# Rows of x W1 gathered in the first edge stage, VectorE additions in the second, GpSimd drains behind gathers

## What was changed

In the first part, x is loaded in five pieces; four engines form x W1 (its half for x) for all nodes, and it is stored in DRAM as `y_dram`. The first edge stage gathers rows of `y_dram` in place of x. TensorE turns only the edge features, of two slots at a time, multiplies them by a block-diagonal W1 (its half for edges), and adds the gathered rows, turned by a matmul with the identity, to the same sums in PSUM. In the second edge stage VectorE adds gathered rows and edge features in SBUF (`add_rows`), in place of the two matmuls, and the sums of ten slots fit in PSUM; the addition into the table comes five slots later. GpSimd drains behind every fourth slot of the first edge stage and every eighth of the second.

```diff
@@ -95,9 +95,11 @@
     x_v = x.rearrange("(p t) c -> p t c", p=NP)
     out_v = out.rearrange("(p t) c -> p (t c)", p=NP)
     h_dram = nc.dram_tensor("h_scratch", (G, D, EG), fp32, kind="Internal").ap()
+    y_dram = nc.dram_tensor("y_scratch", (NODES, D), fp32, kind="Internal").ap()
     x1_dram = nc.dram_tensor("x1_scratch", (NODES, D), fp32, kind="Internal").ap()
     counts_dram = nc.dram_tensor("counts_scratch", (NODES,), fp32, kind="Internal").ap()
     shares_dram = nc.dram_tensor("shares_scratch", (NODES,), fp32, kind="Internal").ap()
+    y_v = y_dram.rearrange("(p t) c -> p (t c)", p=NP)
     x1_v = x1_dram.rearrange("(p t) c -> p (t c)", p=NP)
 
     def col(v):
...
@@ -248,13 +263,22 @@
                     @block.sync
                     def _(sp):
                         sp.dma_start(src_rows[:, :], src_v).then_inc(s_src, 16)
+                        for n in range(XLOADS):
+                            sp.dma_start(x_nodes[:, n * XC:(n + 1) * XC],
+                                         x_v.rearrange("p t c -> p (t c)")[:, n * XC:(n + 1) * XC]).then_inc(s_x[n], 16)
                         sp.dma_start(dst_rows[:, :], dst_v).then_inc(s_dst, 16)
                         sp.dma_start(base_in[:, :], first_v, allow_slow_non_contiguous=True).then_inc(s_first, 16)
-                        sp.dma_start(x_nodes[:, :], x_v.rearrange("p t c -> p (t c)")).then_inc(s_x, 16)
+                        for n in range(XLOADS):
+                            sp.wait_ge(y_taken, QUADS // XLOADS * (n + 1))
+                            sp.dma_start(y_v[:, n * XC:(n + 1) * XC], y_nodes[:, n * XC:(n + 1) * XC]).then_inc(y_stored, 16)
 
                     @block.scalar
                     def _(act):
-                        for to, of in ((W3_sb[:, 0, :], W3), (W3_sb[:, 1, :], W3), (W1_sb[:, :], W1),
+                        act.wait_ge(s_blocks, 1)
+                        for h in (0, D):
+                            act.dma_start(Wx[h:h + D, h:h + D], W1[0:D, :]).then_inc(s_blocks_in, 16)
+                        for to, of in ((We[0:D, 0:D], W1[D:2 * D, :]), (We[D:P, D:P], W1[D:2 * D, :]),
+                                       (W3_sb[:, 0, :], W3), (W3_sb[:, 1, :], W3),
                                        (b1c[0:D, :], col(b1)), (b1c[D:P, :], col(b1)),
                                        (g1c[0:D, :], col(g1)), (g1c[D:P, :], col(g1)),
                                        (be1c[0:D, :], col(be1)), (be1c[D:P, :], col(be1)),
...
@@ -262,6 +286,12 @@
                                        (be2c[:, :], col(be2)), (b3c[:, :], col(b3)),
                                        (eps_c[:, :], eps1.partition_broadcast(P))):
                             act.dma_start(to, of).then_inc(s_w, 16)
+                        for c in range(QUADS):
+                            act.wait_ge(x_turned, c + 1)
+                            if c >= 2:
+                                act.wait_ge(y_put, c - 1)
+                            act.activation(xT[:, c % 2, :, :].rearrange("p a n -> p (a n)"),
+                                           PS[:, 4 + c % 2, 0:2 * NP], ACT.Copy).then_inc(xT_taken, 1)
 
                     @block.gpsimd
                     def _(pool):
...
@@ -289,8 +319,34 @@
                                 pe.wait_ge(pieces_taken, q - 1)
                             turn_indices(pe, q, q, index_tiles(src_rows), pieces_put)
 
+                        def turn_x(c):
+                            if c % (QUADS // XLOADS) == 0:
+                                pe.wait_ge(s_x[c // (QUADS // XLOADS)], 16)
+                            if c >= 2:
+                                pe.wait_ge(xT_taken, c - 1)
+                            for a in range(2):
+                                last = nc.tensor.transpose(PS[:, 4 + c % 2, a * NP:(a + 1) * NP],
+                                                           x_nodes[:, (2 * c + a) * P:(2 * c + a + 1) * P],
+                                                           ident[0:NP, 0:NP])
+                            last.then_inc(x_turned, 1)
+
+                        pe.wait_ge(s_blocks_in, 32)
+                        turn_x(0)
+                        for c in range(QUADS):
+                            if c + 1 < QUADS:
+                                turn_x(c + 1)
+                            pe.wait_ge(xT_taken, c + 1)
+                            if c >= 2:
+                                pe.wait_ge(y_taken, c - 1)
+                            for a in range(2):
+                                last = nc.tensor.matmul(PS[0:NP, 6 + c % 2, a * P:(a + 1) * P], xT[:, c % 2, a, :],
+                                                        Wx[:, :], start=True, stop=True)
+                            last.then_inc(y_put, 1)
+
                     @block.vector
                     def _(dve):
+                        nc.vector.memset(Wx[:, :], 0.0)
+                        nc.vector.memset(We[:, :], 0.0).then_inc(s_blocks, 1)
                         nc.vector.memset(table[:, TABLE_POOL:], 0.0)
                         dve.wait_ge(s_src, 16)
                         for q in range(S):
...
@@ -302,6 +358,10 @@
                             take_indices(q, q, src_idx[:, 0:G * TG]).then_inc(pieces_taken, 1)
                         dve.wait_ge(pieces_taken, S)
                         nc.vector.tensor_copy(idx_flat, src_idx[:, 0:S * TG])
+                        for c in range(QUADS):
+                            dve.wait_ge(y_put, c + 1)
+                            nc.vector.tensor_copy(y_nodes[:, 2 * c * P:2 * (c + 1) * P],
+                                                  PS[0:NP, 6 + c % 2, 0:2 * P]).then_inc(y_taken, 1)
 
 
             most = sb(here, "most", [P, 1])
...
             bad = sb(here, "bad", [P, 1])
             flag_f = sb(here, "flag_f", [1, 1])
             RING = 2 * S
-            Z = sb(here, "Z", [P, RING, TG, 2 * D])
-            ZT = sb(here, "ZT", [P, 2, EG])
+            E = sb(here, "E_a", [P, S, TG, 2, D])
+            Y = sb(here, "Y_a", [P, S, TG, 2, D])
+            ET = sb(here, "ET", [P, S, EG])
...
@@ -352,26 +413,33 @@
                 @block.sync
                 def _(sp):
                     def body(k, slots):
-                        for s in range(slots):
-                            wait_at(sp, rows_done, k, BODY, s + 1 - RING)
-                            sp.dma_start(Z[:, s % RING, :, D:2 * D], edge_v[at(k, BODY, s)]).then_inc(e_loaded[s % RING], 16)
+                        for q in range(-(-slots // 2)):
+                            wait_at(sp, e_turned, k, 10, q + 1 - S)
+                            for s in range(2 * q, min(2 * q + 2, slots)):
+                                sp.dma_start(E[:, q % S, :, s % 2, :],
+                                             edge_v[at(k, BODY, s)]).then_inc(e_loaded[q % S], 16)
 
                     all_bodies(sp, body)
-                    sp.wait_ge(s_x, 16)
+                    for n in range(XLOADS):
+                        sp.wait_ge(s_x[n], 16)
 
                 @block.gpsimd
                 def _(pool):
+                    pool.wait_ge(y_stored, 16 * XLOADS)
+                    carry_wait(pool)
                     for g in range(G):
                         r = g % RING
-                        if g >= RING:
-                            pool.wait_ge(rows_done, g + 1 - RING)
+                        if g >= RING and g % 2 == 0:
+                            pool.wait_ge(dense_done, g // 2 + 1 - S)
                             carry_wait(pool)
                         for j in range(TG):
                             n = g * TG + j
                             nc.gpsimd.indirect_dma_start(
-                                out=Z[:, r, j, 0:D], out_offset=None, in_=x,
+                                out=Y[:, r // 2, j, r % 2, :], out_offset=None, in_=y_dram,
                                 in_offset=bass.IndirectOffsetOnAxis(ap=src_idx[:, n:n + 1], axis=0)
                             ).then_inc(gathered[r], 16)
+                        if g % 4 == 3:
+                            pool.drain()
 
...
@@ -396,41 +464,47 @@
                                      stop=True).then_inc(bad_sum, 1)
                     pe.wait_ge(windows_ready, 1)
 
-                    def turn_rows(k, s):
-                        r = s % RING
-                        wait_at(pe, zt_taken, k, BODY, s - 1)
-                        pe.wait_ge(e_loaded[r], at(k, 32, 16 * (s // RING) + 16))
-                        pe.wait_ge(gathered[r], at(k, 32 * TG, 16 * TG * (s // RING) + 16 * TG))
+                    def turn_edges(k, q, alone):
+                        parts = D if alone else P
+                        wait_at(pe, et_taken, k, 10, q - 1)
+                        pe.wait_ge(e_loaded[q % S], at(k, 64, 32 * (q // S) + (16 if alone else 32)))
                         for j in range(TG):
-                            last = nc.tensor.transpose(banks(2 * (s % 2), 2, P, EG)[:, j * P:(j + 1) * P],
```

(143 more changed lines are left out.)

## The computation

```python
x1 = layernorm(x + GNN_A(x, edge)),  out = layernorm(x1 + GNN_B(x1, edge))

GNN_A:  h    = concat([x[src], edge_attr]) @ W1 + b1          # 400000 x 128 @ 128 x 64
        msg  = silu(batchnorm_over_all_edges(h) * g1 + be1)
        agg  = segment_sum(msg, dst) / max(count(dst), 1)
        a    = silu(batchnorm_over_nodes(concat([x, agg]) @ W2 + b2) * g2 + be2)
GNN_B:  msg  = relu(x1[src] + edge_attr)
        agg  = segment_sum(msg, dst)
        b    = relu(((1 + eps) * x1 + agg) @ W.T + b)
```

## Baseline

| | us |
|---|---|
| median of 3 runs | 8829.65 (8826.58 to 8830.04) |
| the profiled execution | 8828.75, span 8827.0 |
| PE / PE weight load busy | 5441.5 (62%) / 3082.3 (35%) |
| DVE busy | 1861.3 (21%) |
| ACT busy | 1266.3 (14%) |
| POOL busy | 5978.8 (68%) |

### One profiled run, no edit

The page is one execution under the profiler, slowest core; times in us unless marked ns, Lnnn a source line. Parts: engine busy times, 40 slices in busy tenths (PEclk is TensorE's granted clock), DMA queues, the critical chain, the costliest instruction groups (busy, mean ns, idle before and its releaser), DMA issues. The chain is left out here.

```text
span 8827.0 us, 84087 instructions
## 1 busy us (share of the span) xinstructions
PE 5441.5 (62%) x22658; PEld 3082.3 (35%) x22658; DVE 1861.3 (21%) x4868; ACT 1266.3 (14%) x2056; POOL 5978.8 (68%) x6272
## 2 busy tenths in 40 slices
PE   4555555555555555558985666666666666666666
PEld 2222222222222222227872333333333333333333
DVE  3222222222222222227764000100010001000102
ACT  0111111111111111115664000000000000000001
POOL 7777777777777777770002777777777777777773
PEclk7555555555555555659996555555555555555555
DMA  3333333333333333335552222222222222222221
GB/s 99 80 77 79 77 79 78 79 78 79 77 79 77 79 77 79 77 72 155 169 153 69 53 52 52 53 52 52 52 53 52 52 52 53 52 52 52 53 52 32
DMA packets 800216, 638.45 MB, mean 72 GB/s; under 512 B 532452, under 2 KB 618704, under 8 KB 799369
## 3 DMA queue, kind: packets, MB, share of 16 engines
q1 hardware_dynamic: 553308, 326.50, 13.8%
q0 software_dynamic: 200416, 208.55, 12.1%
q10 hardware_dynamic: 46400, 102.52, 3.9%
HBM read 528.15 MB, written 108.90 MB: 72 GB/s over the span
## 5 line engine op out<-in xcount | busy, mean ns | idle before, releaser
L1198 POOL DMA_INDIRECT X<-x_scratch,src_idx x3125 | 2959.8, 947 | 1025.1 <-issue 951.5
L371 POOL DMA_INDIRECT Z<-in_x_dram,src_idx x3125 | 2988.8, 956 | 971.2 <-issue 951.7
L405 PE MATMUL PS<-ident,Z 128*128 128x128 f32 x3125 | 741.4, 396 | 1692.4 <-DMA Z<-in_x_dram,src_idx 1685.5
L1212 PE MATMUL PS<-X,ident 128*128 128x320 f32 x1250 | 855.8, 786 | 1455.5 <-DMA X<-x_scratch,src_idx 1455.5
L416 PE MATMUL PS<-ZT,W_sb 128*64 128x320 f32 x2500 | 1460.4, 739 | 0.0
L405 PEld LDWEIGHTS PS<-ident,Z 128*128 128x128 f32 x3125 | 522.5, 201 | 2023.8 <-issue 1746.2
L1212 PEld LDWEIGHTS PS<-X,ident 128*128 128x128 f32 x1250 | 300.2, 298 | 2031.5 <-DMA X<-x_scratch,src_idx 2031.0
L456 ACT ACTIVATE ZT<-PS 128x640 f32<-128x640 f32 x625 | 439.4, 703 | 3504.3 <-PE PS L405 3504.3
L522 DVE BATCH_NORM_STATS2 stats<-PS 128x320 f32 (+1 forms) x624 | 279.3, 489 | 3038.9 <-remote 3016.8
L1209 PE MATMUL PS<-E,ident 128*128 128x320 f32 x1250 | 890.1, 815 | 11.9 <-DMA E<-in_edge_attr_dram 11.9
L1220 PEld LDWEIGHTS PS<-hot_c,msg_c 128*64 128x64 f32 x6250 | 704.2, 220 | 509.9 <-issue 509.0
(11 more groups left out here) (135 smaller groups left out, 2559.3 us busy)
## 6 DMA issues: line engine op xcount, KB each, us to landing
Z<-in_edge_attr_dram SPq DMA_DIRECT2D x625, 160.0 KB, 3.4
E<-in_edge_attr_dram SPq DMA_DIRECT2D x625, 160.0 KB, 2.2
h_scratch<-h_ring ACTq DMA_DIRECT2D x312, 320.0 KB, 2.6
hT<-h_scratch SPq DMA_DIRECT2D x312, 320.0 KB
Z<-in_x_dram,src_idx POOLq DMA_INDIRECT x3125
X<-x_scratch,src_idx POOLq DMA_INDIRECT x3125, 2.5
x_nodes<-in_x_dram SPq DMA_DIRECT2D x1, 3125.0 KB
x_ring<-in_x_dram SPq DMA_DIRECT2D x25, 125.0 KB
```

The costliest lines, as they stand in the source:

```text
L371: nc.gpsimd.indirect_dma_start(out=Z[:, r, j, 0:D], out_offset=None, in_=x, in_offset=bass.IndirectOffsetOnAxis(ap=src_idx[:, n:n + 1], ax ...
L405: last = nc.tensor.transpose(banks(2 * (s % 2), 2, P, EG)[:, j * P:(j + 1) * P], Z[:, r, j, :], ident[:, :])
L1198: nc.gpsimd.indirect_dma_start(out=X[:, r, j, :], out_offset=None, in_=x1_dram, in_offset=bass.IndirectOffsetOnAxis(ap=src_idx[:, n:n + 1] ...
L1212: nc.tensor.matmul(PS[:, s % SUMS, 0:HC], ident[:, :], X[:, r, :, :].rearrange("p t c -> p (t c)"), start=False, stop=True).then_inc(sum_p ...
```

## Measured

Change in run time: +9.1%.

The changed kernel takes 9627.31 us (median of 8 runs, 9624.59 to 9631.88) against 8829.45 us (8 runs): a ratio of 1.0905, interval 1.0893 to 1.0917. It is 797.9 us slower; the prediction was 9050 us, with a range that ended at 9165.

The account below looks back on a forecast made before the run. GpSimd's gathers were taken to bound both edge stages. 8830 + 30 (later start) + 35 (drains) + 160 (held gathers) = 9055 us; predicted 9050 us, range 8865 to 9165.

Parts of the forecast that it names:

- GpSimd bounds both edge stages, and work taken off TensorE gains nothing: Both edge stages: 3125 gathers at 1.25 us need 3906 us of 3940.5 and 3912; lighter TensorE work gains nothing directly.
- 234 drains at no more than an issue gap of 0.30 us each: +35 us: GpSimd, both edge stages: 156 + 78 drains, each between nothing and one 0.30 us issue gap, estimated at +35 us.
- VectorE's additions in the second stage hold up gathers that begin with them: +160 us, 65% hit at 0.40 us: Second edge stage: 625 adds, 65% of them holding up a gather by about 0.40 us, +160 us.
- The gathers start later: +30 us: Before the first edge stage: gathers wait until x W1 is in DRAM, starting at about 60 us, not 29.5: +30.
- The first stage's contention: First edge stage: gathers held up by VectorE, at most 35 us in all before, would stay near that.
- the strongest argument for a faster kernel: Whole kernel: adds miss, 35 us go, drains free, middle stage at full clock saves up to 73: about 8750 us; faster 0.10.

## Afterwards

### Why the prediction was wrong

The change made the kernel 798 us slower, and 741 us of that are 234 drains on GpSimd, which sets the time of both edge stages. The evidence: with the same drains and nothing else of the change, the kernel before took 9547.4 us, 721 more; with the drains taken out, the changed kernel took 8945.4 us, 682 less.

- *GpSimd bounds both edge stages, and work taken off TensorE gains nothing.* Right. TensorE's busy time fell from 5441.5 to 3638.1 us, and both edge stages still followed the gathers, one every 1.25 us, plus what stood between them.

- *234 drains at no more than an issue gap of 0.30 us each: +35 us.* This is the step that failed. They measured 2.83 us each behind 20 gathers (156 of them) and 3.84 us behind 40 (78 of them): 441 + 300 = 741 us, twenty-one times the estimate. The bound was taken from the gap between two gathers, as if a drain were one more small instruction. But the gap at a drain holds time that went on after the recorded end of the last gather. Behind 20 gathers the rows landed 2.42 us after the last gather began, the drain ended 0.85 us later, and the next gather began 0.80 us after that: 4.07 us from gather to gather in place of 1.25. The trace of the kernel before could have told: both its edge stages end with a drain on GpSimd, which ended 3.75 and 3.74 us after the last gather's recorded end. Taken as the length of the gap, in place of 0.30 us, that gives some 810 us for 234 drains (an estimate). Two drains in a row show that it isn't a fixed price of each drain: the second added 0.10 us. The range, which took 0.30 us as the most, could not hold the outcome.

- *VectorE's additions in the second stage hold up gathers that begin with them: +160 us, 65% hit at 0.40 us.* The additions did hold up gathers; the size was wrong. Without drains, 287 of the 625 additions (46%) held up a gather, by 0.28 us each: 81 us. Putting this stage's additions back on TensorE, still without drains, brought its gathers back to a mean of 947 ns, from 971, and the kernel from 8945.4 to 8881.2 us. With the drains in place only 91 did, 26 us. The cost of a hit was put too high because its condition was worked out from one gather: the prediction let additions that begin up to 0.13 us into a gather hold it, and such late ones would cost the most. In the trace only additions that began 0.04 us or more ahead of a gather held it up: an addition that began 0.06 us ahead made a gather 1.25 us long, and none that began with a gather or behind it stretched one. Both inputs of such an addition are in SBUF, which is how the prediction described an operation that holds a gather up. In the trace before, each of the 94 one-hot operations (two inputs in SBUF) that began 0.05 to 0.19 us ahead of a gather stretched it, by 0.08 to 0.48 us; 175 operations that read PSUM were begun at the same distance and still ran, and none stretched its gather by more than 0.013 us. The gather did little to the addition in turn: additions that began 0.03 us or more behind the start of a gather of 0.94 us kept their 0.49 to 0.50 us, and nearer to it the longest took 0.57 us, 0.08 more.

- *The gathers start later: +30 us.* Right in sign, low in size: the first gather moved from 29.5 to 84.2 us, +54.7. The last store of x W1 was issued at 60.3 us, 31 us after the gathers had begun before, as estimated. But the gathers also wait for it to land, which came 24 us later (60.3 to 84.2 us). The five stores are 625 DMA packets of 5,120 bytes in the trace, and these ran from 53.9 to 82.9 us: 22 per us before the first packet of the edge features' loads behind them (66.4 us) and 21 per us after it. So most of this wait is the stores' own 3.2 MB; the loads can have added little.

- *The rest.* The first stage's contention was forecast to stay near 35 us, and was 24, for 35 before. The middle stage at a granted clock of 0.90, for 0.89, and the last part gained 6 us together, where the strongest argument for a faster kernel had hoped for 73. That lighter TensorE work would bring the middle stage to full clock was an assumption, and no run shows it: where that work fell most, in the second edge stage (2455.8 to 801.1 us busy), the granted clock went from 0.53 to 0.50. The argument's other terms fell as well: the drains were not free, and the additions did not all miss.

With the drains at their measured price, and the additions and the start as they came out, the sum is 8830 + 741 + 55 + 10 - 6 = 9630 us, against 9627.3 measured.

When a drain ends is shown for few gathers, and why it ends later for many is open. Behind 5 gathers it ended 0.240 to 0.255 us after the landing of the last rows, behind 20 it ended 0.852 to 0.868 us after, even where these landed late (a landing after 11.7 us made one gap 12.4 us long). Behind 40, 80 and 160 the steadier distance is that to the last gather's recorded end, 3.32 to 3.34, 6.59 to 6.60 and 7.40 to 7.42 us, while that to the landing was 1.73 to 2.01, 5.09 to 5.23 and 5.82 to 6.03: in a stage with a drain behind every 80 gathers, VectorE used the last rows 2.48 us after their gather began, and GpSimd began the next gather 5.87 us after that.

| gathers since the last drain | added by the drain, us | when the drain ended |
|---|---|---|
| 5 | 2.68 | 0.24 us after the landing |
| 20 | 2.80 to 2.87 | 0.85 us after the landing |
| 40 | 3.82 to 3.84 | 3.32 us after the last gather's end |
| 80 | 7.11 | 6.59 us after the last gather's end |
| 160 | 7.92 | 7.40 us after the last gather's end |
| 3125 (ends of the stages without drains) | no gather follows | 3.74 to 3.75 us after the last gather's end |

Both stages gave the same price for 20 and for 40. Three rules fail on this table: one price for all drains of a stage, a price that grows in a straight line, and, by its last row, a wait that only grows with the number of gathers. What work is behind the waits at 40 gathers and more isn't shown by any run.

### What to carry to other kernels

Before a drain goes onto the engine that sets the time, price it from one that was measured: the two drains at the ends of the edge stages of the kernel before ended 3.75 us behind the last gather, while the gaps at the new drains became 3.13 and 4.15 us. The 0.30 us between two gathers was no upper bound for a wait. When a change moves work between engines that aren't the bottleneck, look at what the bottleneck itself now does differently (its own waits, its start, what runs beside it); that was the whole outcome here, though a third of TensorE's busy time went away. An operation released by a DMA's landing can meet the issuing engine at a fixed beat (2.5 us after an issue, with an issue every 1.25 us), so offsets of a few hundredths of a microsecond decided here whether it cost 0.3 us each time (0.05 us ahead of a gather) or at most 0.02 us (0.03 us ahead).

### What the runs showed of the hardware

- A drain on GpSimd behind indirect gathers of 128 rows of 256 bytes added 2.7 to 7.9 us, by the number of gathers since the last one (5 to 160); a second drain right behind it added 0.10 us. Behind 5 gathers it ended 0.24 us after the last rows had landed and behind 20 gathers 0.85 us after (within 0.02 us wherever the trace has the landing); behind 40, 80 and 160 it ended 3.32, 6.59 and 7.40 us after the last gather's recorded end (within 0.02 us).
- The drain's own record is under the sequencer (17.4 us long behind 20 gathers, with twelve gathers that begin in it). On the engine the time shows as "issue" or, where a semaphore wait stands behind the drain, under the name of another engine: 469 us were put down to TensorE in the kernel before with drains, at the same gaps of 3.1 us, though the turns that these waits need had ended 53 us or more before.
- A two-input addition in SBUF (0.49 us) on VectorE that began 0.05 to 0.19 us ahead of a gather stretched the gather by 0.18 to 0.32 us. Begun 0.03 us ahead or later, it stretched none by more than 0.02 us, and was itself up to 0.08 us longer if it began between 0.04 us ahead of the gather and 0.02 us behind its start. In the trace before, none of the 175 operations of VectorE that read PSUM and began 0.05 to 0.19 us ahead stretched a gather by more than 0.013 us.
